# Scores of an attention from 12-bit head and remainder on the two row halves of the array

### Which function is being tuned?

```python
q_lat = hidden_states @ Wq_down.T + bq_down
kv_lat = hidden_states @ Wkv_down.T + bkv_down
q_half = q_lat @ Wq_up.T + bq_up
q = jnp.concatenate([q_half, _apply_rotary(q_half, cos, sin)], -1)
k_half = kv_lat @ Wk_up.T + bk_up
k = jnp.concatenate([k_half, _apply_rotary(k_half, cos, sin)], -1)
v = kv_lat @ Wv_up.T + bv_up
# q, k, v: 16 heads of 16
scores = jnp.einsum('bhqd,bhkd->bhqk', q, k) / math.sqrt(HD)
attn = jax.nn.softmax(scores, axis=-1)
out = jnp.einsum('bhqk,bhkd->bhqd', attn, v)
# attention: out @ Wo.T + bo
# ffn: a shared gated unit, and one expert of eight for each token (top 1)
```

### Which lines change?

Queries and keys are held as a float32r head of 12 bits and a float32r remainder. Three products of parts (head-head, head-remainder, remainder-head) take 48 rows; the negated maximum, cut the same way, takes two more. The heads of a group lie on the two 64-row halves of the array, two on each, and the program alternates: a score tile on one half, half of a maximum tile on the other. The split takes two VectorE operations instead of a chain of five on ScalarE and VectorE. The loads of a group's keys drop from 6 to 4, and those of half its queries from 6 to 4. The rotary partner, before a product with swapped halves on VectorE, now comes from a second projection with swapped columns, and GpSimd multiplies it by the sine. In the front, maxima begin at the second shared unit rather than after the fifth; 26 come ahead of the loop instead of 24, 20 of them ahead of the later part of the routing. The key stacks' one rows come from a tile on the chip.

```diff
@@ -46,10 +47,11 @@
 NG = NH // GH
 HALF = T // 2
 STRIP = P // GH
-PARTS_Q = (0, 0, 0, 1, 1, 2)
-PARTS_K = (0, 1, 2, 0, 1, 0)
-KROWS = len(PARTS_Q) * HD
-ROWS = KROWS + 3
+SIDES = 2
+SLOTS = GH // SIDES
+SIDE = P // SIDES
+KROWS = 3 * HD
...
 ARENA = STACKS_AT + NG * STACK
-STACK_LOADS = (12, 6)
...
 WARM_UP = 16
...
 LEAD = 3
-WIDE = 2 * NG * NT - 12
-AHEAD = 24
+AHEAD = 26
+OVER = AHEAD - 16
+WIDE = (2 * NG * 16 - AHEAD) // 2
 UP = ((1, 0), (0, 0), (1, 1), (0, 1))
...
                 s, c = UP[n % 4]
-                sp.wait_ge(low_ready, n + 1)
-                sp.dma_start(part_dram[s][:, octet, :, c * HALF:(c + 1) * HALF].rearrange("a p t -> p a t"),
-                             parts[:, s, :, c * HALF:(c + 1) * HALF]).then_inc(parts_stored[n], 16)
-
-            def load_stacks(g):
-
-
-                for row, n_parts in ((0, 3), (3, 2), (5, 1)):
-                    for a in range(n_parts):
-                        sp.dma_start(k_stack[HD * (row + a):HD * (row + a + 1), g, :, :],
-                                     part_rows(1, a, a + 1, g, 0, T).rearrange("a d h t -> (a d) h t")).then_inc(stacks_in[g][0], 16)
-                load_q(g, 0)
+                for a, ready in enumerate((high_ready, low_ready)):
+                    sp.wait_ge(ready, n + 1)
+                    sp.dma_start(part_dram[s][octet, :, a, :, c * HALF:(c + 1) * HALF],
+                                 parts[:, s, a, c * HALF:(c + 1) * HALF]).then_inc(parts_stored[n], 16)
+
+            def load_k(g):
+
+
+                for side in range(SIDES):
+                    at_ = side * SIDE
+                    for row, a in ((0, 0), (HD, 0)):
+                        n = (1, 2)[row > 0]
+                        sp.dma_start(k_words[at_ + row:at_ + row + n * HD, g, :, :], part_rows(1, a, a + n, g, side, 0, T))\
+                            .then_inc(stacks_in[g][0], 16)
             def load_q(g, c):
-                for row, a in enumerate(PARTS_Q):
-                    sp.dma_start(q_stack[HD * row:HD * row + HD, g, c, :, :],
-                                 part_rows(0, a, a + 1, g, c * HALF, (c + 1) * HALF).rearrange("a d h t -> (a d) h t"))\
-                        .then_inc(stacks_in[g][c], 16)
+                for side in range(SIDES):
+                    at_ = side * SIDE
+                    for row, n in ((0, 2), (2 * HD, 1)):
+                        sp.dma_start(q_words[at_ + row:at_ + row + n * HD, g, c, :, :],
+                                     part_rows(0, 0, n, g, side, c * HALF, (c + 1) * HALF)).then_inc(stacks_in[g][c], 16)
             def negmax_load(m, g, c):
                 sp.wait_ge(negmax_copied, m + 1)
-                for a in range(3):
...
+            for n, (s, c) in enumerate(UP):
+                act.wait_ge(up_psum, n + 1)
+                nc.scalar.activation(plain[:, s, c * HALF:(c + 1) * HALF], ps[:, (6 + n) % 8, :], ACT.Identity,
+                                     bias=up_bias[:, s:s + 1]).then_inc(plain_ready, 1)
+            act.wait_ge(turned_in, 64)
+            for n, (s, c) in enumerate(UP):
+                act.wait_ge(turned_psum, n + 1)
+                nc.scalar.activation(rot_b[n], ps[:, (6 + n) % 8, :], ACT.Identity,
+                                     bias=turned_bias[:, s:s + 1]).then_inc(turned_ready, 1)
...
+                act.wait_ge(parts_stored[n], 32)
+                nc.scalar.copy(parts_r[:, s, 0, c * HALF:(c + 1) * HALF], plain[:, s, c * HALF:(c + 1) * HALF]).then_inc(high_ready, 1)
+
             act.wait_ge(zeros_in, 16)
-
...
+            for u in range(6):
+                shared_unit(u)
+                if u >= 2:
+                    high(u - 2)
+            for i in range(2):
+                nc.scalar.copy(token_act[:, i:i + 1], lat_bias[:, :]).then_inc(probs_ready, 1)
+            act.wait_ge(negmax_turned, 1)
+            nc.scalar.copy(negmax_rows[:, :], ps[0:32, 1, 0:P]).then_inc(negmax_copied, 1)
+            shared_unit(6)
...
+            for n, (s, c) in enumerate(UP):
                 tt = slice(c * HALF, (c + 1) * HALF)
-                for lo in (0, 64):
-                    nc.vector.tensor_tensor(rot_b[n][lo:lo + 64, :], plain[64 - lo:128 - lo, s, tt], sin_t[64 - lo:128 - lo, tt],
-                                            ALU.mult).then_inc(swapped, 1)
+                dve.wait_ge(plain_ready, n + 1)
...
+                                        ALU.max, negate=True).then_inc(max_read, 1)
+
+
+
+            def negmax_cut(m, c):
+                src = negmax[:, c, :, :]
+                dve.wait_ge(max_read, 16 * (m + 1))
+                if m > 0:
+                    dve.wait_ge(negmax_turned, m)
+                nc.vector.tensor_copy(cut_r[:, :, 0, :], src).then_inc(split_step, 1)
+                dve.wait_ge(split_step, m + 1)
+                nc.vector.tensor_tensor(cut_r[:, :, 1, :], src, cut[:, :, 0, :], ALU.subtract).then_inc(negmax_split, 1)
+
+            for n in range(4):
+                row_max(n, 0, n)
+            dve.wait_ge(rank_psum, 1)
+            nc.vector.tensor_copy(ranks.rearrange("p a t e -> p (a t e)"), ps[:, 1, 0:2 * NT * E]).then_inc(ranks_ready, 1)
+            for n in range(4, 16):
+                row_max(n, 0, n)
+            negmax_cut(0, 0)
+            for n in range(16, 20):
+                row_max(n, 1, n % 16)
...
-            for n in range(AHEAD):
-                row_max(n, n // 16, n % 16)
-                if n == 15:
-                    negmax_cut(0, 0)
+            for n in range(20, AHEAD):
+                row_max(n, 1, n % 16)
...
             def rotate(n):
                 s, c = UP[n]
                 tt = slice(c * HALF, (c + 1) * HALF)
-                pool.wait_ge(high_ready, n + 1)
-                pool.wait_ge(swapped, 2 * n + 2)
-                nc.gpsimd.tensor_tensor(plain[:, s, tt], plain[:, s, tt], cos_t[:, tt], ALU.mult).then_inc(rot_a_ready, 1)
-                pool.wait_ge(rot_a_ready, n + 1)
+                pool.wait_ge(turned_ready, n + 1)
+                nc.gpsimd.tensor_tensor(rot_b[n], rot_b[n], sin_t[:, tt], ALU.mult).then_inc(rot_step, 1)
+                pool.wait_ge(low_ready, n + 1)
+                nc.gpsimd.tensor_tensor(plain[:, s, tt], plain[:, s, tt], cos_t[:, tt], ALU.mult).then_inc(rot_step, 1)
+                pool.wait_ge(rot_step, 2 * n + 2)
                 nc.gpsimd.tensor_tensor(plain[:, s, tt], plain[:, s, tt], rot_b[n], ALU.add).then_inc(rot_ready, 1)
-            for n in range(4):
+            def low(n):
                 s, c = UP[n]
                 tt = slice(c * HALF, (c + 1) * HALF)
-                rotate(n)
-                shared_unit(2 * n)
                 pool.wait_ge(high_ready, 5 + n)
-                pool.wait_ge(mid_ready, 3 + n)
-                pool.wait_ge(res2_ready, 3 + n)
-                nc.gpsimd.tensor_tensor(res1[n % 2], plain[:, s, tt], parts[:, s, 0, tt], ALU.subtract).then_inc(res1_ready, 1)
-                shared_unit(2 * n + 1)
-                pool.wait_ge(mid_ready, 5 + n)
-                pool.wait_ge(low_ready, 3 + n)
-                nc.gpsimd.tensor_tensor(res2[n % 2], res1[n % 2], parts[:, s, 1, tt], ALU.subtract).then_inc(res2_ready, 1)
+                nc.gpsimd.tensor_tensor(parts_r[:, s, 1, tt], plain[:, s, tt], parts[:, s, 0, tt], ALU.subtract).then_inc(low_ready, 1)
+
+            pool.wait_ge(rope_in, 48)
+            rotate(0)
+            rotate(1)
+            shared_unit(0)
+            rotate(2)
+            shared_unit(1)
+            rotate(3)
+            for n in range(4):
+                shared_unit(n + 2)
+                low(n)
+            shared_unit(6)
+            shared_unit(7)
             pool.wait_ge(score_ready, 1)
...
-                pool.wait_ge(split_step, 4 * m + 3)
-                nc.gpsimd.tensor_tensor(split2[:, :], split1[:, :], negmax_parts[:, 16:32], ALU.subtract).then_inc(split_step, 1)
-                pool.wait_ge(split_step, 4 * m + 4)
-                nc.gpsimd.tensor_copy(negmax_parts[:, 32:48], split2[:, :]).then_inc(negmax_split, 1)
+                nc.gpsimd.tensor_copy(cut_r[:, :, 0, :], src).then_inc(split_step, 1)
...
+            for n, (s, c) in enumerate(UP):
+                rows = slice(s * SIDE, (s + 1) * SIDE)
                 pe.wait_ge(lat_ready, c + 1)
-                pe.matmul(ps[:, (6 + n) % 8, :], up_wt[:, s * P:(s + 1) * P], lat[:, c * HALF:(c + 1) * HALF],
+                pe.matmul(ps[:, (6 + n) % 8, :], up_wt[rows, s * P:(s + 1) * P], lat[rows, c * HALF:(c + 1) * HALF],
                           start=True, stop=True).then_inc(up_psum, 1)
...
+            pe.wait_ge(turned_in, 64)
+            for n, (s, c) in enumerate(UP):
+                rows = slice(s * SIDE, (s + 1) * SIDE)
+                pe.wait_ge(plain_ready, n + 1)
+                pe.matmul(ps[:, (6 + n) % 8, :], turned_wt[rows, s * P:(s + 1) * P], lat[rows, c * HALF:(c + 1) * HALF],
+                          start=True, stop=True).then_inc(turned_psum, 1)
+
...
```

(141 more changed lines are left out.)

212 lines of the change are left out of this document (56 added, 156 removed).

### Where does the old version spend its time?

How to read it: one execution, slowest core, us unless ns; L and a number is a source line. 1 busy time by engine, 2 the same in 40 slices (tenths; PEclk the granted TensorE clock), 3 DMA queues, 4 the chain that set the end, 5 groups by cost and what they waited for, 6 DMA issues and landing times.

```text
span 380.6 us, 5280 instructions
## 1 busy us (share of the span) xinstructions
PE 353.9 (93%) x1604; PEld 162.8 (43%) x1605; DVE 239.5 (63%) x301; ACT 199.6 (52%) x378; POOL 88.9 (23%) x111
## 2 busy tenths in 40 slices
PE   6599928968999999999999999999999999999995
PEld 2337603431333333323323333222666666566784
DVE  5749998997688887887888788854352112122113
ACT  1185411226778778787877878899122222232200
POOL 3904962524850100021030010132210000000043
PEclk9699976997999999999999999999999999999999
DMA  7917990000598078210004000073101111111025
GB/s 276 323 66 217 156 193 0 26 15 4 109 250 128 0 296 368 114 55 1 2 0 168 0 1 2 0 282 149 28 29 41 41 55 41 41 48 34 28 69 167
DMA packets 21905, 36.40 MB, mean 96 GB/s; under 512 B 3859, under 2 KB 16531, under 8 KB 20723
## 3 DMA queue, kind: packets, MB, share of 16 engines
q1 hardware_dynamic: 17199, 28.16, 25.9%
q0 software_dynamic: 1264, 4.06, 3.5%
q10 hardware_dynamic: 3424, 3.93, 3.0%
HBM read 26.88 MB, written 9.18 MB: 95 GB/s over the span
## 4 chain that ended last, share of the span: by engine, by line
PE 54%; issue 23%; DVE 15%; ACT 3%; POOL 2%; DMA 2%; POOLq 0%; ACTq 0%
PE ps L1009 17%; PE ps L1002 17%; PE ps L939 13%; DVE negmax L647 4%; DVE probs L579 3%; DVE arena L625 2%; POOL work L874 2%; PE ps L966 2%; DVE work L544 1%; PE ps L899 1%; ACT arena L386 1%; PE ps L1054 1%; PE ps L1085 1%; DVE den L679 1%; DMA work<-sorted_y,dest_i 1%
## 5 line engine op out<-in xcount | busy, mean ns | idle before, releaser
L647 DVE TENSOR_REDUCE negmax<-ps 128x1 f32<-128x1024 f32 x128 | 150.2, 1219 | 32.0 <-PE ps L939 32.0
L453 ACT ACTIVATE probs<-ps 128x512 f32<-128x512 f32 x256 | 136.9, 599 | 33.3 <-PE ps L1002 32.9
L939 PE MATMUL ps<-arena 96*128 96x512 bf16 x256 | 69.9, 389 | 13.4 <-DVE negmax L647 13.3
L1002 PE MATMUL ps<-arena 99*128 99x512 bf16 x256 | 78.9, 389 | 0.8 <-ACT probs L453 0.5
L1009 PE MATMUL ps<-probs,v_ones 128*32 128x512 f32 x512 | 69.1, 612 | 0.0
L1002 PEld LDWEIGHTS ps<-arena 99*128 99x128 bf16 x256 | 23.3, 97 | 85.5 <-ACT probs L453 71.3
L1085 PE MATMUL ps<-arena,v_ones 128*128 x120 | 54.1, 593 | 0.0
L939 PEld LDWEIGHTS ps<-arena 96*128 96x128 bf16 x256 | 24.4, 99 | 47.2 <-DVE negmax L647 20.8
L728 DVE COPY v_ones<-ps 128x256 f32<-128x256 f32 x15 | 6.3, 423 | 59.6 <-PE ps L1063 59.6
L966 PE MATMUL ps<-work 128*128 128x512 f32 x64 | 32.5, 626 | 0.0
L1085 PEld LDWEIGHTS ps<-arena,v_ones 128*128 128x128 f32 x120 | 21.8, 192 | 22.4 <-issue 22.4
(11 more groups left out here) (121 smaller groups left out, 304.3 us busy)
## 6 DMA issues: line engine op xcount, KB each, us to landing
arena<-gate_up SPq DMA_DIRECT2D x8, 1024.0 KB, 6.4
arena<-down SPq DMA_DIRECT2D x8, 512.0 KB, 7.2
arena<-parts_k SPq DMA_DIRECT2D x24, 128.0 KB, 4.3
arena<-parts_q SPq DMA_DIRECT2D x48, 64.0 KB, 4.2
sorted_x<-probs POOLq DMA_DIRECT2D x1, 1920.0 KB, 10.2
tile_x<-sorted_x SPq DMA_DIRECT2D x15, 128.0 KB, 2.1
sorted_y<-probs ACTq DMA_DIRECT2D x15, 128.0 KB, 1.7
parts_k<-arena SPq DMA_DIRECT2D x4, 384.0 KB, 2.6
```

The costliest lines, as they stand in the source:

```text
L453: nc.scalar.activation(probs[:, kt % 2, j, :], ps[:, bank, :], ACT.Exp, scale=HD ** -0.5).then_inc(probs_ready, 1)
L647: nc.vector.tensor_reduce(negmax[:, c, i:i + 1], ps[:, 2 + 2 * (i % 2):4 + 2 * (i % 2), :], AX.XY, ALU.max, negate=True).then_inc(max_read, 1)
L939: last = pe.matmul(ps[:, 2 + 2 * (n % 2) + kh, :], q_stack[0:KROWS, g, c, j, qt * P:(qt + 1) * P], k_stack[0:KROWS, g, j, kh * HALF:(kh + ...
L1002: pe.matmul(ps[:, bank, :], k_stack[0:ROWS, g, j, kt * P:(kt + 1) * P], q_stack[0:ROWS, g, c, j, :], start=True, stop=True).then_inc(score ...
```

### How fast was the old version?

| | before |
|---|---|
| time, median of 3 runs | 384.45 us (382.13 to 385.47) |
| span of the profiled execution | 380.6 us |
| TensorE (PE) busy | 353.9 us, 93% |
| VectorE (DVE) busy | 239.5 us, 63% |
| ScalarE (ACT) busy | 199.6 us, 52% |
| GpSimd (POOL) busy | 88.9 us, 23% |
| chain that ended last, by engine | PE 54%, issue 23%, DVE 15%, ACT 3% |
| its largest lines | L1009 17%, L1002 17%, L939 13% |

### Faster or slower?

The edit cost 14.2% of the run time.

The change makes the kernel slower: 437.68 us (median of 4 runs, 436.0 to 440.14) against 384.06 us (median of 4 runs). The ratio is 1.142, with a 95% interval of 1.136 to 1.149. The profiled execution's span went from 380.6 to 438.3 us.

The account below looks back on a forecast made before the run. TensorE was taken to bound the loop before the change, VectorE after it. Gains of 20 us in the loop and 5 us in the front made 384.45 - 25, about 359 us, 80% between 345 and 374.

Parts of the forecast that it names:

- The front: Stretch up to the first exponential: maxima should begin near 40 us, giving only 5 us more gain.
- The loop: 64 steps, first to last exponential: 157 us against 177, a gain of 20 us, at 2.5 us a step.
- TensorE's work bound a step before the change: In the loop before the change, TensorE set the pace: 2.88 us a step with maxima, 2.25 us without.
- float32r runs fast and the two halves overlap: In a loop step, float32r costs about bf16's 0.26 to 0.31 us and halves run together: TensorE under 1.8 us.
- the bound becomes VectorE: In a changed loop step, two reductions of 1.22 us, 2.44 us, set the pace; 2.5 us was taken.
- The weighing: TensorE's weighing in each loop step, taken as 0.53 us (34.1/64).
- The float32 price of 0.53 us: In the loop, 512 columns at float32's price take 0.53 us; even then pairs give 2.65 us a step.
- The tail: Stretch from the last exponential to the end: claimed untouched by the change.
- The strongest way to the other side: In the loop, float32's price without overlap: about 4.8 us a step, kernel near 475 us; slower given 0.09.

### Why was the prediction wrong?

Forecast were 359 us and a gain of 25 us; the change lost 54. The main cause is TensorE's clock in the front: it fell to half in a wait for the first key and query stacks and stayed there for more than 80 us, which cost about 26 us. The second is a step of the loop, forecast at 2.5 us and set by VectorE, which took 3.09 us as a cycle through ScalarE.

**The front (5 us less forecast, 46.7 us more measured).** The forecast set the front by VectorE's work (26 maxima of 1.22 us from about 40 us on), named no wait for the stacks, and took full clock without saying so. In the changed kernel the shared matmuls and the maxima alternate from the second shared unit on, so TensorE stops for 7.28 us when the first key and query stacks are not there yet. In that wait the granted clock goes from 1.00 to 0.50 and stays there until about 132 us, under a mix of float32 matmuls and matmuls of 48 rows that keep TensorE recorded as busy throughout. A period of one maximum and one shared matmul takes 3.17 us, 26 times. With 32 bf16 matmuls of no use put into that wait the clock stayed full, a period took 1.84 us, the first exponential came at 105.9 us instead of 135.7, and the kernel took 409.3 us instead of 437.7. Not all of the 29.8 us between them is the clock: in the traced execution of the changed kernel one normalisation on VectorE took 4.97 us instead of 0.4 beside additions on GpSimd, which the trace with the 32 matmuls does not have. Two other runs with the changed kernel's front and without the long normalisation reached the first exponential at 132.0 and 131.6 us, so about 26 us hang on that one wait and about 4 of the 46.7 us on the normalisation. Filling a second wait, 3.84 us for routing, as well brought the first exponential to 100.2 us, though the loop then lost as much (408.4 us in all).

The kernel before the change also fell to half clock in a wait (TensorE 0 us busy from 50 to 55), and its next matmuls raised it again within ten microseconds, as its windows show:

```profile
50.00:55.00 5.00, 0.00 (x0) 0.00 (x0) 4.66 (x11) 0.62 (x1) 3.61 (x4) 0.76 1.15 188
55.00:60.00 5.00, 1.39 (x3) 0.81 (x4) 4.69 (x13) 0.00 (x0) 0.00 (x0) 0.50 0.32 112
65.00:70.00 5.00, 4.63 (x15) 2.34 (x15) 5.00 (x6) 0.09 (x1) 2.03 (x2) 1.00 0.00 0
```

There the maxima were bf16 matmuls of 96 rows. (In these rows the engines stand in the order TensorE, its weight loads, VectorE, ScalarE, GpSimd, and the granted clock is third from the end.) The wait alone is not the cause, then, but the wait with work behind it that does not bring the clock back. The Trainium skill's page "TensorE: Matmul & The Clock Gate" (Part 1) says that activity releases the throttle and idling restores it. The trace agrees on the fall, 7.28 us of waiting; on the rise it does not, if activity is the profile's busy time, which was 10.00 of 10 us at clock 0.50 from 60 to 110 us. In the changed kernel the clock rose at the end of a stretch (129.71 to 133.13 us) in which four instructions of shared matmuls stand in a row with no maximum between them, as its windows show:

```profile
130.00:132.00 2.00, 2.00 (x3) 0.92 (x4) 1.04 (x1) 0.00 (x0) 0.00 (x0) 0.50 0.00 0
132.00:134.00 2.00, 1.13 (x2) 0.00 (x0) 0.00 (x0) 0.83 (x2) 0.00 (x0) 0.84 0.00 0
```

The same four did not raise it in the kernel with the weighing split (0.50 from 124 to 134 us) nor in that with 32 matmuls added (0.50 from 99 to 105 us), so they do not explain the rise. Which property of the mix keeps the clock down (its data type, its 48 rows on one half of the array, or its gaps) was not separated.

The last 11.2 us are the front's own: even at full clock it was longer than before, 100.2 against 89.0 us. A period of 1.84 us is longer than the 1.22 us of a reduction that the forecast counted; alternating a full-array float32 matmul with a maximum on one half leaves VectorE idle 0.61 us in each, about 16 us in 26. The start was late too: in no trace does the first maximum start before 43.7 us, where the forecast had them begin near 40.

**The loop (20 us less forecast, 10.3 us more measured).** Three statements stood in it. That TensorE's work bound a step before the change was right: with the exponentials halved there the step stayed at 2.90 us. That float32r runs fast and the two halves overlap was nearly right too: pairs can follow each other after 0.34 us, where 0.26 to 0.31 were assumed. The step that failed is "the bound becomes VectorE", two reductions of 2.44 us a step: VectorE stood idle 19.1 of 90 us, waiting for TensorE. A score tile must wait for the exponential that empties its bank, and with two banks a step is a cycle: second score tile, weighing, third score tile, two exponentials. Before the change that cycle had 2.88 us as well, hidden beside TensorE's full 2.88; it can be read from the trace of before, where the weighing, the next score tiles and two exponentials end just as the next score tile starts:

```profile
207.62 1.06 PE L1009 MATMUL ps<-probs,v_ones 128*32 128x512 f32 x8
208.62 0.61 PE L1002 MATMUL ps<-arena 99*128 99x512 bf16 x2
209.04 1.08 ACT L453 ACTIVATE probs<-ps 128x512 f32<-128x512 f32 x2 [0.40 <-PE ps L1002]
210.18 0.10 PEld L1002 LDWEIGHTS ps<-arena 99*128 99x128 bf16 x1 [0.37 <-ACT probs L453]
```

(Start, duration, engine, line.) No maximum stands on the cycle, so making maxima cheap could not shorten it. It became longer, 3.09 us: from the third score tile to its exponential 0.54 us instead of 0.42, and from the second to the weighing 0.43 instead of 0.33. A weight load of a score tile takes 183 ns in the changed kernel and 96 ns before, which would be most of either difference; it was not tried alone. That the cycle is the bound is shown: with exponentials over half of the columns, and all work of TensorE and VectorE kept, a step fell from 3.08 to 2.65 us and the loop from 187.1 to 162.9.

**A term that was mis-sized.** The weighing was put at 0.53 us a step. A float32 matmul is recorded as two instructions here (256 for 125 score tiles), so the row gave 34.1 us for 32 weighings, 1.07 us each. Four pairs of 0.34 us and a weighing of 1.07 make about 2.4 us, still under the measured step, so this alone would not have turned the sign; the weighing is a third of the cycle. The float32 price of 0.53 us for a matmul was halved in the same way.

**The tail** was forecast as untouched and measured 115.5 us against 114.8. **The strongest way to the other side**, halves that do not overlap and float32's price, did not happen; the slowdown came from elsewhere.

### What carries over to other kernels?

Before work is taken off the engine that seems full, follow one step of the loop as a cycle through all engines and write down its length: if it equals the step, cheaper work off that cycle gains nothing, and a longer latency on it costs every step. And read the granted clock beside the durations: a wait can price the whole stretch behind it at half clock, and a change that starts work earlier can make such a wait.

### What did the runs show of the hardware that was not expected?

- While TensorE was recorded as busy 10.00 of 10 us, the granted clock stayed at 0.50 for about 80 us, with float32 matmuls of 128 rows alternating with float32r matmuls of 48 rows; the same sequence kept 1.00 from 45 to 84 us when it began at 1.00. With 32 matmuls added the kernel took 409.3 us instead of 437.7.
- One normalisation of 128x256 on VectorE took 4.97 us instead of 0.41 when seven additions on GpSimd began at the same time, and ended just after the last of them.
- Two float32 matmuls on two column strips take 0.98 us, four on four strips 0.99 us.
- Two float32r matmuls of 512 columns on the two row halves start within 0.01 us of each other, and the next pair follows after 0.34 us. The Trainium skill's page "TensorEngine Tiling (Array Packing)" (Key Properties) says that tiles execute in parallel; the trace agrees with that number.
